# Attention with the keys of all units scaled in new places: first loads in halves, scores beside the fifth projection

**Profiler page.** One profiled execution on the slowest core, in us unless ns is written; L12 is line 12 of the kernel. 1 busy time (PEld: TensorE's weight loads), 2 busy tenths in 40 slices (PEclk: granted clock), 3 DMA queues, 4 the chain that ended last, 5 costly groups with the idle time before them and its releaser, 6 DMA issues. The chain is left out here.

```text
span 126.7 us, 5476 instructions
## 1 busy us (share of the span) xinstructions
PE 106.5 (84%) x2328; PEld 76.9 (61%) x2328; DVE 84.8 (67%) x144; ACT 73.5 (58%) x119; POOL 79.6 (63%) x98
## 2 busy tenths in 40 slices
PE   0589999889576867589499999999999999999990
PEld 0555534334435353448085897888879888877860
DVE  5785587997977436999753992985966347335441
ACT  7933323661919924944399597895995685730000
POOL 8606992899217099604940994949999939558400
PEclk9999999999999999999999999999999999999999
DMA  4999747999999969844995799999399994969983
GB/s 103 343 412 420 319 100 107 123 233 224 193 205 192 206 153 264 279 100 127 289 298 125 210 243 313 179 243 321 87 323 366 270 325 167 312 219 254 375 346 134
DMA packets 25019, 30.11 MB, mean 238 GB/s; under 512 B 2736, under 2 KB 19888, under 8 KB 25008
## 3 DMA queue, kind: packets, MB, share of 16 engines
q1 hardware_dynamic: 19728, 23.75, 64.1%
q0 software_dynamic: 1536, 4.33, 14.8%
q10 hardware_dynamic: 3744, 1.90, 7.0%
HBM read 8.73 MB, written 7.86 MB: 131 GB/s over the span
## 5 line engine op out<-in xcount | busy, mean ns | idle before, releaser
L311 PE MATMUL proj<-xs,wT 128*128 128x512 f32 x64 | 32.5, 643 | 1.6 <-ACT kT L662 1.2
L592 POOL COPY k_turn<-k_flat 128x1024 f32<-128x1024 f32 x8 | 16.1, 2015 | 13.2 <-DMA k_flat<-kT 13.2
L346 PEld LDWEIGHTS banks<-v_quad,a_stat 128*32 128x32 f32 x1024 | 15.8, 108 | 13.6 <-ACT a_stat L686 11.4
L346 PE MATMUL banks<-v_quad,a_stat 128*32 128x68 f32 x1024 | 18.5, 223 | 5.3 <-ACT a_stat L686 4.1
L662 ACT ACTIVATE kT<-proj,par,demod 128x256 f32<-128x256 f32 x32 | 15.9, 564 | 10.3 <-PE proj L311 8.0
L311 PEld LDWEIGHTS proj<-xs,wT 128*128 128x128 f32 x64 | 12.1, 205 | 14.6 <-issue 14.6
L529 DVE RECIPROCAL inv_sum<-banks 128x32 f32<-128x32 f32 x16 | 5.7, 355 | 22.4 <-PE banks L346 22.4
L330 PE MATMUL score<-k_quad,k_side 128*32 128x64 f32 x1024 | 17.6, 219 | 3.4 <-issue 3.4
L686 ACT ACTIVATE a_stat<-banks,par 128x512 f32<-128x512 f32 x16 | 10.1, 684 | 16.4 <-PE banks L336 11.3
L611 POOL TENSOR_TENSOR wo<-wT,style 128x256 f32<-128x256 f32 x32 | 19.2, 630 | 0.5 <-PE proj L319 0.4
L319 PE MATMUL proj<-xs,wo 128*128 128x256 f32 x80 | 18.6, 381 | 0.0
(11 more groups left out here) (41 smaller groups left out, 115.9 us busy)
## 6 DMA issues: line engine op xcount, KB each, us to landing
xT<-x_in SPq DMA_DIRECT2D x8, 512.0 KB, 6.9
o_scratch<-mixed SPq DMA_DIRECT2D x7, 512.0 KB, 6.3
y<-xT SPq DMA_DIRECT2D x7, 512.0 KB, 5.2
k_flat<-kT SPq DMA_DIRECT2D x43, 64.0 KB, 3.6
v_quad<-v_flat SPq DMA_DIRECT2D x16, 136.0 KB, 5.4
v_quad<-v_flat POOLq DMA_DIRECT2D x16, 136.0 KB, 4.9
k_quad<-k_turn SPq DMA_DIRECT2D x16, 128.0 KB, 6.0
k_quad<-k_turn POOLq DMA_DIRECT2D x16, 128.0 KB, 5.1
```

Source lines behind the costliest of these rows:

```text
L311: last = pe.matmul(proj[c][:], wT[:, 0, i, c * P:(c + 1) * P], xs[:, n, i], start=(i == 0), stop=(i == CH - 1))
L346: last = pe.matmul(mix[STRIP * strip:STRIP * (strip + 1), b, m * QUADS * DE:(m + 1) * QUADS * DE], a_stat[:, beta, call].rearrange("p t h ...
L592: pool.tensor_copy(k_turn[u % 2][:], k_flat[u % CBUF][:].rearrange("p h r -> p r h")).then_inc(k_turn_ready, 1)
```

**Old kernel.**

| what | before |
|---|---|
| time, median of 3 runs | 128.64 us (128.06 to 129.06) |
| profiled execution: its time, its span | 128.76 us, 126.7 us |
| busy share: PE, DVE, ACT, POOL | 84%, 67%, 58%, 63% |
| PE busy, of 9 us from 31 to 40 | 5.75 us |
| PE busy, of 10 us each from 40, 50 and 60 | 7.23, 8.25, 7.69 us |
| PE busy, of 10 us each from 70, 80 and 90 | 9.72, 9.95, 9.96 us |
| granted TensorE clock | 1.00 in every such stretch up to 120 us |

**Computes.**

```python
def modulated_linear(x, s, aff_w, aff_b, w, b):
    style = s @ aff_w.T + aff_b
    w_mod = w[None, :, :] * style[:, None, :]
    demod = jax.lax.rsqrt(jnp.sum(w_mod * w_mod, axis=2) + EPS)
    w_mod = w_mod * demod[:, :, None]
    return jnp.einsum('bni,boi->bno', x, w_mod) + b
kx = modulated_linear(x, s, k_aff_w, k_aff_b, k_w, k_b)
kx = kx.reshape(B, N, H, D)
q = k = v = kx
scores = jnp.einsum('bnhd,bnjd->bnhj', q, k) / math.sqrt(D)
A = jax.nn.softmax(scores, axis=-1)
out = jnp.einsum('bnhj,bnjd->bnhd', A, v).reshape(B, N, F)
out = modulated_linear(out, s, o_aff_w, o_aff_b, o_w, o_b)
return x + out
```

**Modification.** The first weights and the x of unit 0 are loaded in two halves each, and the first projection runs over the first half of the input features for both output halves, then the variance sums, then the second half. The sums for the second styles (those of the output projection) and their demodulation move to later units. On ScalarE the runs it issues per unit go from 3, 3, 3, 3, 3 to 4, 2, 2, 2, 2 for the first five units; SyncE issues the rest of the eight. The first scores of unit 0 stand between the two output halves of the fifth projection, with the first exponent between the two copies of it. The scaling of x for units 6 and 7 moves from VectorE to GpSimd. VectorE's transpose of unit 1 (`turn_v(1)`) moves into the loop's first step, and GpSimd's scaling of the output weights (`scale_w`) moves behind its first turns. Lines that only declare counters are cut.

```diff
@@ -25,7 +25,8 @@
 LAST = UNITS - 1
 LATE = 3
 LAG = 6
-ACT_RUNS = (3, 3, 3, 3, 3, 2, 2, 2)
+EARLY = UNITS - 2
+ACT_RUNS = (4, 2, 2, 2, 2, 2, 2, 2)
 OBUF = 2
 WIDTH = 2 * DE
 EPS = 1e-8
@@ -122,10 +123,15 @@
         def of_batch(tokens, b):
             return tokens.rearrange("p (q b r) -> p b q r", q=QUADS, b=BPU)[:, b]
+        def tokens_and_keys(u, i, b):
+            return (xT[:, u, i].rearrange("p (v b k q) -> p b q v k", v=GROUPS, b=BPU, q=QUADS)[:, b],
+                    xs[:, u % 2, i].rearrange("p (q b v k) -> p b q v k", v=GROUPS, b=BPU, q=QUADS)[:, b])
         def o_of_batch(tokens, b):
             return tokens.rearrange("p (v b k) -> p b v k", v=GROUPS, b=BPU)[:, b]
         params_loaded, ident_loaded = sem("params_loaded"), sem("ident_loaded")
+        first_x_loaded, first_weights_loaded = sem("first_x_loaded"), sem("first_weights_loaded")
         weights_loaded = [sem(f"weights_loaded{m}") for m in range(2)]
         x_loaded = [sem(f"x_loaded{u}") for u in range(UNITS)]
         style_summed, style_ready, style_squared = sem("style_summed"), sem("style_ready"), sem("style_squared")
...
@@ -159,6 +166,17 @@
         y_projected = [sem(f"y_projected{c}") for c in range(CH)]
         y_stored = sem("y_stored")
+        def wait_x(engine, u):
+            if u == 0:
+                engine.wait_ge(first_x_loaded, 16)
+            engine.wait_ge(x_loaded[u], 16)
+        def wait_w(engine, m):
+            if m == 0:
+                engine.wait_ge(first_weights_loaded, 16)
+            engine.wait_ge(weights_loaded[m], 16)
         def wait_o_free(queue, u):
             if u == 1:
                 queue.wait_ge(k_flat_loaded[UNITS - LATE], 16 * GROUPS)
@@ -256,8 +274,9 @@
                 sp.dma_start(y[u], xT[:, u]).then_inc(y_stored, 16)
             sp.dma_start(par[:, 0:head], params[:, 0:head]).then_inc(params_loaded, 16)
-            load_w(0)
-            load_x(0)
+            for i, (w_sem, x_sem) in enumerate([(first_weights_loaded, first_x_loaded), (weights_loaded[0], x_loaded[0])]):
+                sp.dma_start(wT[:, 0, i], weights[0, i * P:(i + 1) * P]).then_inc(w_sem, 16)
+                sp.dma_start(xT[:, 0, i], x[0, :, i]).then_inc(x_sem, 16)
             sp.dma_start(par[:, head:], params[:, head:]).then_inc(ident_loaded, 16)
             load_x(1)
             load_w(1)
@@ -268,7 +287,8 @@
                 move_k(sp, u, range(GROUPS - ACT_RUNS[u]))
                 if u - 1 < NBUF:
                     load_k_quad(sp, u - 1, LOWER, k_lower_loaded)
-                    load_v_quad(sp, u - 1, LOWER, v_lower_loaded)
+                if u % 2 == 1:
+                    load_v_quad(sp, u // 2, LOWER, v_lower_loaded)
             load_k_quad(sp, NBUF, LOWER, k_lower_loaded)
             for u in range(LAST):
                 if u > 0:
@@ -353,25 +373,38 @@
             pe.wait_ge(params_loaded, 16)
             sum_style(0)
+            pe.wait_ge(first_weights_loaded, 16)
+            pe.wait_ge(first_xs_ready, 1)
+            for c in range(CH):
+                pe.matmul(proj[c][:], wT[:, 0, 0, c * P:(c + 1) * P], xs[:, 0, 0], start=True, stop=False)
             sum_var(0)
             pe.wait_ge(weights_loaded[0], 16)
-            for u in range(UNITS - LATE):
+            pe.wait_ge(xs_ready, 1)
+            for c in range(CH):
+                pe.matmul(proj[c][:], wT[:, 0, 1, c * P:(c + 1) * P], xs[:, 0, 1],
+                          start=False, stop=True).then_inc(k_projected[c], 1)
+            for u in range(1, UNITS - LATE - 1):
+                pe.wait_ge(xs_ready, u + 1)
                 for c in range(CH):
-                    pe.wait_ge(xs_ready, u + 1)
-                    if u > 0:
-                        pe.wait_ge(proj_read[c], u)
+                    pe.wait_ge(proj_read[c], u)
                     project(u % 2, c)
-                    if u == 0 and c == 0:
-                        pe.wait_ge(ident_loaded, 16)
-                        sum_style(1)
-                    if u == 0 and c == 1:
-                        sum_var(1)
+                if u == 1:
+                    pe.wait_ge(ident_loaded, 16)
+                    sum_style(1)
+                if u == 2:
+                    sum_var(1)
+            pe.wait_ge(xs_ready, UNITS - LATE)
+            pe.wait_ge(proj_read[0], UNITS - LATE - 1)
+            project(0, 0)
             pe.wait_ge(k_side_ready, 1)
             wait_k_quad(pe, 0)
             scores(0, 0)
+            pe.wait_ge(proj_read[1], UNITS - LATE - 1)
+            project(0, 1)
             scores(0, 1)
             pe.wait_ge(exp_ready, 1)
             turn(0)
@@ -419,7 +452,7 @@
                 def first_half(n, k):
                     with pe.If(it < 1):
                         pe.wait_ge(proj_read[0], read[k])
-                        pe.wait_ge(xs_ready, UNITS - LATE + 1 + k)
+                        pe.wait_ge(late_xs_ready, k)
                         project(n, 0)
                     with pe.Else():
                         pe.wait_ge(proj_read[0], read[k])
@@ -467,12 +500,14 @@
                 dve.tensor_tensor(style_sq[:, m], style[:, m], style[:, m], ALU.mult).then_inc(style_squared, 1)
             def square_w(m):
-                dve.wait_ge(weights_loaded[m], 16)
+                wait_w(dve, m)
                 dve.tensor_tensor(w_sq[:, m], wT[:, m], wT[:, m], ALU.mult).then_inc(w_squared, 1)
-            def demodulation(m):
+            def add_eps(m):
                 dve.wait_ge(var_summed, m + 1)
                 dve.tensor_scalar(var[:, m], var_sum[m], EPS, None, ALU.add).then_inc(var_ready, 1)
+            def demodulation(m):
                 dve.wait_ge(root_ready, m + 1)
                 dve.reciprocal(inv0[:, m], root[:, m]).then_inc(demod_step, 1)
                 dve.wait_ge(demod_step, 4 * m + 1)
@@ -484,18 +519,20 @@
                 dve.wait_ge(demod_step, 4 * m + 4)
                 dve.tensor_tensor(demod[:, m], newton[:, m], inv0[:, m], ALU.mult).then_inc(mix_read if m else demod_ready, 1)
-            def scale_x(u):
-                dve.wait_ge(x_loaded[u], 16)
+            def scale_x(u, chunks=range(CH)):
+                if u == 0:
+                    dve.wait_ge([first_x_loaded, x_loaded[0]][chunks[0]], 16)
+                else:
+                    dve.wait_ge(x_loaded[u], 16)
                 if u > 1:
                     for c in range(CH):
                         dve.wait_ge(k_projected[c], u - 1)
-                for i in range(CH):
+                for i in chunks:
                     for b in range(BPU):
-                        tokens = xT[:, u, i].rearrange("p (v b k q) -> p b q v k", v=GROUPS, b=BPU, q=QUADS)[:, b]
-                        keys = xs[:, u % 2, i].rearrange("p (q b v k) -> p b q v k", v=GROUPS, b=BPU, q=QUADS)[:, b]
+                        tokens, keys = tokens_and_keys(u, i, b)
                         last = dve.tensor_scalar(keys, tokens,
                                                  style[:, 0, i, BPU * u + b:BPU * u + b + 1], None, ALU.mult)
-                last.then_inc(xs_ready, 1)
+                last.then_inc(xs_ready if CH - 1 in chunks else first_xs_ready, 1)
             def spread_side(u):
                 dve.wait_ge(k_turn_ready, u + 1)
@@ -550,29 +587,29 @@
                 dve.memset(v_flat[n][:, :, 0:WIDTH:WIDTH - 1], 1.0).then_inc(ones_set, 1)
             dve.memset(v_quad[0][:, 0:3], 0.0).then_inc(v_quad_zeroed[0], 1)
             styles(0)
+            scale_x(0, (0,))
             square_w(0)
-            scale_x(0)
+            scale_x(0, (1,))
+            scale_x(1)
+            add_eps(0)
             demodulation(0)
-            scale_x(1)
-            styles(1)
             square_w(1)
             scale_x(2)
-            demodulation(1)
             scale_x(3)
+            styles(1)
             turn_v(0)
             scale_x(4)
             spread_side(0)
-            turn_v(1)
-            spread_side(1)
+            add_eps(1)
+            demodulation(1)
             scale_x(5)
             center(0)
+            spread_side(1)
             for step in range(STEPS):
                 if step + 1 < STEPS:
                     center(step + 1)
                 if step == 0:
-                    scale_x(6)
-                if step == 2:
-                    scale_x(7)
+                    turn_v(1)
                 if step % 2 == 0 and step // 2 + 2 < UNITS:
                     turn_v(step // 2 + 2)
                 divide(step)
@@ -591,15 +628,29 @@
                     pool.wait_ge(k_side_ready, u - 1)
                 pool.tensor_copy(k_turn[u % 2][:], k_flat[u % CBUF][:].rearrange("p h r -> p r h")).then_inc(k_turn_ready, 1)
+            def scale_late_x(u):
+                wait_x(pool, u)
+                for c in range(CH):
+                    pool.wait_ge(k_projected[c], u - 1)
+                for i in range(CH):
+                    for b in range(BPU):
+                        tokens, keys = tokens_and_keys(u, i, b)
```

(47 more changed lines are left out.)

**Effect.** Change in run time: +4.1%.

The changed kernel takes 134.05 us (median of 4 runs, 133.48 to 137.61) where the kernel before takes 128.85 us beside it: a ratio of 1.041, 95% interval 1.031 to 1.051. It is slower by 5.2 us. The forecast was 125.5 us.

The account below looks back on a forecast made before the run. TensorE was taken to bound the second half of the span, with gains lying before it where it waits: 128.64 - 2.0 + 0.5 - 2.0 = 125.1, taken as 125.5 us, range 122.8 to 128.3.

Parts of the forecast that it names:

- First scores near 29.4 us, a gain of 2.0 us: Stretch before the first scores: halves, earlier scores and fewer ScalarE runs bring them from 31.36 to near 29.4 us, k_quad limiting.
- What is gained at the scores reaches the mixing: From first scores into the loop: the 2.0 us gain carries on, less about 0.5 us for the third unit's turn.
- The sum: Whole kernel: 128.64 - 2.0 (first scores) + 0.5 (third unit's turn) - 2.0 (VectorE in the loop) = 125.1 us.
- the third unit's turn: On GpSimd, now behind the scaling: takes about 0.5 us back from the gain at the first scores.
- GpSimd's scaling is paid "with no one waiting in most places": On GpSimd: four operations of about 630 ns a unit, with no one waiting for them in most places.
- VectorE gains the transpose "where it waits anyway": VectorE in the loop: takes on unit 1's transpose, about 2 us, at a place where it waits anyway.
- VectorE's relief in the loop is worth 2.0 us: VectorE in the loop: loses the late scaling, 4.00 us beside GpSimd, which held up the exponent; counted as 2.0 us.
- TensorE keeps what was gained: Behind the loop's relieved part: TensorE is full and keeps the earlier gains, to 125.1 us, taken as 125.5.
- The way to the slower side: GpSimd's late scaling, ahead of v_quad's upper half and third turn, slowed beside VectorE, starves the loop's first steps: 130.5 us.

**Why the prediction was wrong.**

**The main cause.** The kernel became slower because of the order that the change gave to GpSimd and VectorE around the first scores; a kernel that keeps the halves, the place of the scores and the runs is back at a ratio of 1.009. GpSimd's scaling of the output weights and of the x of unit 6 ran beside VectorE's second demodulation and x of unit 5, which stand ahead of the first row maximum, and stretched them: one product took 2.39 us instead of 0.19. The first exponent came at 39.07 us instead of 34.40. Then VectorE's transpose of unit 1, moved into the loop's first step, held ScalarE's, GpSimd's and SyncE's queues until about 43.5 us, and ScalarE's copy for the first mixing, behind its issues, came at 45.06 us instead of 37.66. Together the first mixing started at 46.38 us instead of 38.97. With both undone (the transpose back ahead of the loop, the two scalings behind GpSimd's turn of unit 2) it started at 39.21 us and the ratio to the kernel before fell from 1.041 to 1.009 (1.003 to 1.015). With the transpose alone put back the ratio was 1.020 (0.998 to 1.041), about half of the loss, as far as so wide an interval lets one say. TensorE's clock fell while it waited (0.67 of full from 40 to 50 us) and stayed at 1.00 in that stretch with both undone; how much of the 5.2 us is the slower clock by itself was not separated.

**First scores near 29.4 us, a gain of 2.0 us: mis-sized.** They came at 30.62, a gain of 0.7 us. The halves brought the first projection forward by 1.2 us, but that of unit 1, forecast at about 14 us, only by 0.35 to 15.14: the variance sums now stand behind the first half of the projection, so that the first demodulation started at 11.70 us instead of 7.58. That k_quad's issue would hardly move was right (25.01 against 24.32 us). What ended TensorE's wait for these scores was, in the changed kernel's profile, VectorE's masked copy of unit 0, 4.33 us long. In two kernels that differ from it only later (ScalarE's last runs moved, or GpSimd's scalings held back) this copy took 1.43 and 1.46 us and k_quad's DMA ended the wait, at 31.36 and 30.61 us, as the prediction had it. So the long copy did not set when the scores came; why it was long stays open.

**What is gained at the scores reaches the mixing: the step that failed.** The sum went from the scores straight to the loop, with 0.5 us set for the third unit's turn, and it had ScalarE free 1 us earlier for the first masked copy because it issues two runs instead of three. Between the scores and the mixing stand a row maximum on VectorE, an exponent on ScalarE, a turn, and that copy behind ScalarE's own issues. From the first scores to the first mixing the changed kernel took 15.8 us, the kernel before 7.6: 8.2 us more where the sum had 0.5. The two runs did take less time (1.39 us against 3.02), but they were issued at 43.62 us instead of 34.59, since they waited for the transpose. What stands ahead of that row maximum in VectorE's program, and ahead of those issues, was not followed.

**GpSimd's scaling is paid "with no one waiting in most places": wrong.** Its price was near the forecast (752 ns an operation against about 630). What it cost was on VectorE: when GpSimd was made to wait for the first subtraction, with VectorE's order unchanged, the row maximum started at 33.09 instead of 37.62 us. The Trainium skill, "SBUF — State Buffer", section "Who interferes with whom", says that a VectorE instruction with two SBUF inputs contends with a GpSimd instruction that reads SBUF; the trace agrees, 2.39 us beside GpSimd and 0.19 without it.

**VectorE gains the transpose "where it waits anyway": wrong.** The cost was not VectorE's own 1.9 us but what waited for them: three in-order queues had an issue that waited for this transpose, and the work behind it waited too. GpSimd's turn of unit 2 went from 37.41 to 44.83 us, and to 38.95 with the transpose alone put back.

**VectorE's relief in the loop is worth 2.0 us: the direction was right.** From the first to the 8th mixing the changed kernel is 4.5 us quicker than the kernel before (33.7 against 38.2 us). Part of that is catching up behind the late start: with the start repaired (first mixing at 39.21 us) the same stretch took 35.2 us, 3.0 less than in the kernel before, with GpSimd still doing the late scaling. That is more than the forecast, but the relief alone was not tried.

**TensorE keeps what was gained: not shown, and doubtful.** With the start repaired the kernel was 2.8 us ahead at the 8th mixing and 1.1 at the last. Between these its scores waited 0.91 and 0.80 us where the kernel before had no gap, and SyncE's issue of k_quad for unit 5 was hardly earlier than before (71.93 against 72.15 us). That SyncE's queue is the limit there is read from the trace and was not tried.

**The way to the slower side** that the prediction named, GpSimd's scaling ahead of the third turn and slowed beside VectorE, had the right pair of engines and place; VectorE was the one slowed more, and the turn was late because of the transpose. Its 130.5 us were too low, and its chance of 0.11 too small.

**What to carry to other kernels.**

When an operation moves into a program that runs in order, list for each queue what stands behind the waits that now end later: here one transpose of 1.9 us held three queues, the first mixing through ScalarE's and the turn of unit 2 through GpSimd's. When work is moved to GpSimd or to another place in its program, look at which VectorE operations run in the same microseconds, and price them too: here four operations on GpSimd took 2.32 us and cost VectorE 2.2. Time gained at the head of a chain counts only if every operation up to TensorE's next work on that chain keeps it.

**What the runs showed of the hardware.**

VectorE's small product, 0.19 us long alone, did not slip in between GpSimd's operations: it started at 31.34 us, beside the first of four (31.35, 2.32 us together), and ended at 33.73, after the last. With ScalarE's runs moved it took 2.70 us, with the transpose put back alone 2.27 us, each beside the same four; in the first of these the profile has it start 0.33 us ahead of them (31.40 against 31.73), though starts on GpSimd are rough.

TensorE's granted clock fell with its wait of 5.09 us: the next turn took 1.11 us where the kernel before took 0.66, the next projection 3.62 where it took 1.88, and the mean from 40 to 50 us was 0.67, between the full 2.4 GHz and the half. Where the wait was 0.30 us, the clock stayed at 1.00. The slow projection was on the path where ScalarE's issues no longer held the copy: there the first mixing followed right behind it.
